# Spreading the first attention's values by whole rows, with other heads' columns cleared on GpSimd

### What does this kernel compute?

```python
h = einsum('bld,hd->blh', patches, W) + b              # 768 -> 192
q, k, v = (layernorm(h) @ W.T + b for each of q, k, v) # 12 heads of 16
q, k = rope(rmsnorm(q, g)), rope(rmsnorm(k, g))
scores  = einsum('bqhd,bkhd->bhqk', q, k)
pattern = square(scores / 16) * causal                 # 36 x 36, no softmax
z = einsum('bhqk,bkhd->bqhd', pattern, v)
h = h + z @ Wo.T
h = h + routed_lora_softmax_attention(layernorm(h))
```

### What was edited?

Each image's values are brought by one DMA of whole 192-column rows: a source access of stride zero writes every row to the three rows of its three heads. GpSimd then multiplies the tile by a 0/1 mask (`own_values`), and the value matmuls wait for that. The mask is a new input, loaded once. The clearing of `v1x` goes away. The ring that holds queries and keys shrinks from 16 to 15 images. The token matmuls name two PSUM views by turns, with a second issue counter; both views are bank 7. The lists of steps of every engine are arranged anew; `gather1`, `own_values` and the rest stand in other places, and some copies and squares change between ScalarE and VectorE.

```diff
-    QRING = 16 * S
+    QRING = 15 * S
...
+        vmask = sb("vmask", [KEYS, D])
...
-        ps_tok = banks[7][:, 0:D]
+        ps_tok = [banks[7][:, 0:D], banks[7][:, 0:D]]
...
             def gather1(g):
 
                 first, n = span(g)
-                if g == 0:
-                    sp.wait_ge(zeros_set, ZEROS)
                 if g >= NV:
                     sp.wait_ge(z1_done, g - NV + 1)
                 for t in range(first // P, (first + n - 1) // P + 1):
                     sp.wait_ge(v1_spilled[t % NW], 16 * (t // NW + 1))
-                for h, f in itertools.product(range(HH), range(2)):
-                    c = slice((f * HH + h) * 2 * DH, (f * HH + h + 1) * 2 * DH)
-                    sp.dma_start(v1x[g % NV][h:KEYS:HH, 0:n // S, c],
-                                 v1_rows[first:first + n, c].rearrange("(i j) e -> j i e", j=S))\
+                for i in range(n // S):
+                    at = first + i * S
+                    sp.dma_start(v1x[g % NV][:, i, :], v1_rows[at:at + S, :].unsqueeze(1).broadcast_to([S, HH, D]))\
                         .then_inc(v1_spread[g % NV], 16)
...
             def values1(g):
...
-                pe.wait_ge(v1_spread[g % NV], 16 * 2 * HH * (g // NV + 1))
+                pe.wait_ge(v1_own_set, g + 1)
                 pe.wait_ge(pat_set, g + 1)
...
+            def own_values(g):
+
+                if g == 0:
+                    pool.wait_ge(vmask_in, 16)
+                pool.wait_ge(v1_spread[g % NV], 16 * sum(GROUPS[k][1] for k in range(g % NV, g + 1, NV)))
+                rows = v1x[g % NV][:, 0:GROUPS[g][1], :]
+                nc.gpsimd.tensor_tensor(rows, rows, vmask[:, :].unsqueeze(1).broadcast_to([KEYS, GROUPS[g][1], D]),
+                                        ALU.mult).then_inc(v1_own_set, 1)
...
             for i in range(NV):
-                nc.gpsimd.memset(v1x[i][:, :, :], 0.0).then_inc(zeros_set, 1)
                 nc.gpsimd.memset(v2x[i][:, :, :], 0.0).then_inc(zeros_set, 1)
```

More of the change, by code:

```diff
@@ L226, in vit_tower @@
         v1_spilled = [sem(f"v1_spilled{i}") for i in range(NW)]
+        v1_own_set = sem("v1_own_set")
+        vmask_in = sem("vmask_in")
         v1_spread = [sem(f"v1_spread{i}") for i in range(NV)]
@@ L253, in vit_tower @@
         z2_below_set = sem("z2_below_set")
[L254 removed]
+        ZEROS = NV + 1
         PADS = 1
@@ new lines, in _ @@
+            spill1(2); spill1(3); load(7); load_o1(); gather1(2); load_last(); load(8); spill1(4); gather1(3)
+            load(9); gather1(4); spill1(5); gather1(5); spill1(6); gather1(6); spill2(0); load(10); load(11)
+            spill1(7); gather1(7); spill2(1); spill1(8); load(12); gather1(8); spill2(2); gather2(0); gather2(1)
+            spill1(9); gather1(9); load(13); gather2(2); spill1(10); gather1(10); spill2(3); spill2(4)
+            gather1(11); spill1(11); gather2(3); gather1(12); spill2(5); load(14); store(0); gather2(4)
@@ new lines, in _ @@
+            gather1(13); store(1); spill1(12); load(15); gather2(5); gather1(14); spill2(6); spill1(13)
+            load(16); store(2); gather2(6); store(3); spill2(7); gather2(7); load(17); gather2(8); spill2(8)
+            spill1(14); gather1(15); gather1(16); store(4); spill1(15); spill2(9); gather2(9); gather1(17)
+            store(5); spill2(10); gather2(10); spill1(16); gather2(11); gather1(18); gather1(19); spill2(11)
+            spill1(17); spill2(12); gather2(12); store(6); gather2(13); gather1(20); gather1(21); store(7)
@@ L383, in tokens @@
             def tokens(t):
[L384 to L387, removed]
+                if t % 2 == 0:
+                    after(h0_set, "tok")
+                    after(v2_copied, "qx")
+                    after(qk2_copied, "qx")
+                    after(h0_set, "tokb")
+                    issued["tok"] = t + 1
+                else:
+                    after(h0_set, "tok")
+                    after(v2_copied, "qx")
+                    after(qk2_copied, "qx")
+                    after(h0_set, "tokb")
+                    issued["tokb"] = t + 1
                 pe.wait_ge(x_in[t % NX], loads(t, NX))
@@ L391, in tokens @@
                         pe.wait_ge(tok_in[c // 2], 16 * (1 if c == 0 else 2))
-                    mm = nc.tensor.matmul(ps_tok, x_sb[t % NX][:, c, :], tok_w[:, c, :],
+                    mm = nc.tensor.matmul(ps_tok[t % 2], x_sb[t % NX][:, c, :], tok_w[:, c, :],
                                           start=(c == 0), stop=(c == CK - 1))
@@ new lines, in _ @@
+            begin_qk2(1); end_q2(1); end_k2(1); project_q1(8); project_k1(8); gate(2); output1(4); turn_qk1(6)
+            tokens(10); values1(6); scores1(7); turn_qk1(7); scores2a(0); scores2b(0); begin_qk2(2); turn_cat(2)
+            values1(7); turn_x2(3); scores1(8); end_k2(2); end_q2(2); turn_xn(9); turn_qk2(1); output1(5)
+            gate(3); project_q1(9); project_k1(9); turn_x2(4); scores2a(1); scores2b(1); turn_qk1(8); tokens(11)
+            values1(8); turn_prob(0); scores1(9); turn_qk2(2); turn_xn(10); turn_cat(3); values2(0)
@@ new lines, in _ @@
+            begin_qk2(3); end_q2(3); end_k2(3); turn_prob(1); scores2a(2); scores2b(2); turn_qk1(9); values2(1)
+            gate(4); project_q1(10); project_k1(10); turn_x2(5); output2(0); output1(6); turn_qk2(3)
+            scores1(10); turn_xn(11); values1(9); tokens(12); scores2a(3); turn_cat(4); scores2b(3)
+            turn_prob(2); begin_qk2(4); end_q2(4); end_k2(4); values2(2); turn_x2(6); project_q1(11); gate(5)
+            project_k1(11); output2(1); turn_qk2(4); output1(7); tokens(13); scores2a(4); scores2b(4)
@@ new lines, in _ @@
+            turn_prob(3); values1(10); turn_cat(5); turn_qk1(10); values2(3); turn_xn(12); output1(8)
+            begin_qk2(5); end_q2(5); end_k2(5); project_q1(12); project_k1(12); gate(6); turn_prob(4)
+            output2(2); scores1(11); turn_xn(13); turn_x2(7); tokens(14); turn_qk2(5); scores1(12); values2(4)
+            turn_cat(6); scores2a(5); turn_qk1(11); scores2b(5); project_k1(13); begin_qk2(6); end_q2(6)
+            end_k2(6); turn_x2(8); scores2a(6); project_q1(13); scores2b(6); turn_qk1(12); gate(7); values1(11)
@@ new lines, in _ @@
+            output2(3); scores1(13); turn_qk2(6); output1(9); tokens(15); turn_prob(5); scores2b(7); scores2a(7)
+            turn_prob(6); values2(5); values1(12); turn_xn(14); turn_cat(7); scores1(14); turn_qk1(13)
+            begin_qk2(7); end_q2(7); end_k2(7); project_k1(14); project_q1(14); gate(8); begin_qk2(8)
+            turn_qk2(7); output2(4); values1(13); values2(6); turn_x2(9); turn_xn(15); scores2b(8); turn_cat(8)
+            values1(14); scores2a(8); turn_prob(7); end_q2(8); end_k2(8); project_k1(15); project_q1(15)
@@ new lines, in _ @@
+            begin_qk2(11); turn_prob(10); values2(9); turn_qk2(10); output1(12); output2(7); scores1(17)
+            output1(13); turn_xn(17); turn_cat(11); scores2b(11); turn_qk1(16); scores2a(11); values1(17)
+            end_k2(11); end_q2(11); turn_x2(12); scores1(18); values2(10); scores2b(12); turn_qk2(11)
+            scores2a(12); gate(12); project_k1(17); values1(18); output2(8); scores1(19); turn_prob(11)
+            turn_cat(12); output1(14); begin_qk2(12); project_q1(17); turn_x2(13); end_k2(12); end_q2(12)
@@ new lines, in _ @@
+            scores2a(13); scores2b(13); turn_prob(12); gate(13); turn_qk2(12); output1(15); values2(11)
+            begin_qk2(13); scores2b(14); turn_cat(13); scores2a(14); turn_x2(14); values2(12); end_k2(13)
+            end_q2(13); turn_prob(13); output2(9); turn_qk1(17); begin_qk2(14); gate(14); values2(13)
+            scores1(20); turn_qk2(13); output2(10); values1(19); scores1(21); turn_cat(14); scores2a(15)
+            scores2b(15); turn_x2(15); end_k2(14); end_q2(14); values1(20); turn_prob(14); gate(15); output1(16)
@@ new lines, in _ @@
+            copy_prob(6); copy_cat(7); copy_z2(5); squares(14); copy_k1(13); copy_v2(7); copy_qk2(7)
+            copy_q1(13); copy_v1(14); square_qk(14); copy_z1(12); router_exp(8); copy_k2(7); copy_q2(7)
+            copy_z1(13); copy_x2T(9); copy_xnT(15); copy_cat(8); copy_z2(6); copy_qk2(8); copy_v2(8)
+            copy_z1(14); copy_v1(15); copy_prob(7); square_qk(15); exps(8); copy_k2(8); router_exp(9)
+            copy_q2(8); squares(15); copy_q1(14); copy_k1(14); copy_cat(9); copy_prob(8); copy_z2(7)
@@ new lines, in _ @@
+            copy_x2T(10); copy_v2(9); copy_qk2(9); exps(9); copy_k2(9); router_exp(10); copy_xnT(16); copy_q2(9)
+            squares(16); copy_z2(8); copy_cat(10); copy_k1(15); copy_z1(15); copy_q1(15); exps(10); copy_x2T(11)
+            square_qk(16); copy_v2(10); copy_v1(16); copy_qk2(10); copy_z1(16); copy_prob(9); copy_prob(10)
+            router_exp(11); copy_z2(9); copy_k2(10); copy_q2(10); squares(17); copy_xnT(17); copy_cat(11)
+            copy_k1(16); copy_q1(16); exps(11); copy_qk2(11); copy_x2T(12); squares(18); copy_z2(10)
@@ new lines, in _ @@
```

(116 more changed lines are left out.)

277 lines of the change are left out of this document (61 added, 216 removed).

### What does the profiler show before the change?

One profiled execution on the slowest core, in us unless ns is written; L12 is line 12 of the kernel. 1 busy time (PEld: TensorE's weight loads), 2 busy tenths in 40 slices (PEclk: granted clock), 3 DMA queues, 4 the chain that ended last, 5 costly groups with the idle time before them and its releaser, 6 DMA issues.

```text
span 307.0 us, 7422 instructions
## 1 busy us (share of the span) xinstructions
PE 281.0 (92%) x2250; PEld 269.0 (88%) x2250; DVE 221.5 (72%) x741; ACT 192.4 (63%) x553; POOL 164.5 (54%) x131
## 2 busy tenths in 40 slices
PE   5599889999999989999999999999999699997785
PEld 3589889999999989899989899999989599987774
DVE  2488978876879695778797878678987615787460
ACT  1328757755876763773975968676767646756641
POOL 5368979758668436552736473838348203232140
PEclk9799999999999995999999999999999958999895
DMA  5935322234223213102000223121102111102110
GB/s 182 340 127 136 92 58 63 64 81 119 55 45 76 66 32 79 35 4 49 13 28 28 61 82 85 33 57 37 42 22 60 31 20 41 36 13 49 38 42 26
DMA packets 43901, 19.52 MB, mean 64 GB/s; under 512 B 32605, under 2 KB 40989, under 8 KB 43864
## 3 DMA queue, kind: packets, MB, share of 16 engines
q1 hardware_dynamic: 42736, 18.32, 22.9%
q10 hardware_dynamic: 1128, 0.74, 0.8%
HBM read 13.73 MB, written 5.31 MB: 62 GB/s over the span
## 4 chain that ended last, share of the span: by engine, by line
PE 69%; DVE 9%; ACT 5%; issue 5%; SPq 5%; DMA 4%; POOL 2%; ACTq 0%; DVEq 0%
PE psum L373 11%; PE psum L392 9%; PE psum L592 7%; PE psum L638 7%; PE psum L477 6%; PE psum L461 6%; PE psum L652 3%; SPq L298 3%; PE psum L490 3%; DMA tok_b<-in_b_tok 2%; PE psum L561 2%; PE psum L563 2%; PE psum L565 2%; PE psum L564 1%; SPq L318 1%
## 5 line engine op out<-in xcount | busy, mean ns | idle before, releaser
L1298 POOL TENSOR_TENSOR rms<-ms,minus_half 128x24 f32<-128x24 f32 x18 | 75.5, 4197 | 4.7 <-DVE ms L1007 4.6
L1312 POOL TENSOR_TENSOR en<-en,rden 72x648 f32<-72x648 f32 (+1 forms) x22 | 27.4, 1243 | 44.2 <-DVE rden L1162 44.2
L392 PE MATMUL psum<-tok_w,x_sb 128*128 128x192 f32 x216 | 42.0, 347 | 7.2 <-DMA x_sb<-in_x_tiles 3.8
L392 PEld LDWEIGHTS psum<-tok_w,x_sb 128*128 128x128 f32 x216 | 37.4, 202 | 8.3 <-DMA x_sb<-in_x_tiles 4.3
L638 PE MATMUL psum<-prob,v2x 108*96 108x72 f32 x256 | 29.4, 271 | 3.8 <-DMA v2x<-v_rows 2.9
L638 PEld LDWEIGHTS psum<-prob,v2x 108*96 108x96 f32 x256 | 28.1, 186 | 4.7 <-issue 4.4
L592 PE MATMUL psum<-k2T,q 96*72 96x108 f32 x256 | 30.6, 267 | 0.4 <-issue 0.4
L779 ACT ACTIVATE k1T<-psum,hmask 96x256 f32<-96x256 f32 (+1 forms) x60 | 26.4, 557 | 5.2 <-PE psum L373 5.2
L1306 POOL TENSOR_TENSOR pat<-pat,keep 108x432 f32<-108x432 f32 (+1 forms) x22 | 24.5, 1113 | 9.3 <-ACT pat L786 9.2
L461 PE MATMUL psum<-q,k1T 96*108 96x72 f32 x256 | 28.3, 261 | 0.1
L461 PEld LDWEIGHTS psum<-q,k1T 96*108 96x108 f32 x256 | 27.1, 179 | 0.5 <-issue 0.5
(11 more groups left out here) (137 smaller groups left out, 780.8 us busy)
## 6 DMA issues: line engine op xcount, KB each, us to landing
x_sb<-in_x_tiles SPq DMA_DIRECT2D x17, 384.0 KB, 3.6
v_rows<-v SPq DMA_DIRECT2D x36, 96.0 KB, 1.7
v1x<-v_rows SPq DMA_DIRECT2D x120, 13.5 KB
v2x<-v_rows SPq DMA_DIRECT2D x120, 13.5 KB
out_h<-out_all SPq DMA_DIRECT2D x18, 96.0 KB, 1.7
z2T<-in_w_qkv SPq DMA_DIRECT2D x2, 356.0 KB
tok_w<-in_w_tok SPq DMA_DIRECT2D x3, 192.0 KB, 3.5
w_in<-in_w_qkv SPq DMA_DIRECT2D x2, 288.0 KB, 8.3
```

The lines of the kernel that those rows point to most:

```text
L392: mm = nc.tensor.matmul(ps_tok, x_sb[t % NX][:, c, :], tok_w[:, c, :], start=(c == 0), stop=(c == CK - 1))
L1298: nc.gpsimd.tensor_tensor(rms[t % NB][:, :], ms[t % NB][:, :], minus_half[:, :], ALU.pow)\
L1312: nc.gpsimd.tensor_tensor(en[g % NB][:, :, 0:n, :], en[g % NB][:, :, 0:n, :], rden[g % NB][:, :, 0:n].unsqueeze(3).broadcast_to([2 * S, CH ...
```

### How fast was the old version?

| | before |
|---|---|
| median of 2 runs | 309.29 us (308.71 to 309.87) |
| profiled execution, its span | 308.85 us, 307.0 us |
| mean granted TensorE clock | 0.95 |
| TensorE matmul busy | 281.0 us (92%) |
| VectorE busy | 221.5 us (72%) |
| ScalarE busy | 192.4 us (63%) |
| GpSimd busy | 164.5 us (54%), 131 instructions |
| DMA | 19.52 MB, 43,901 packets, 32,605 of them under 512 B |
| issues of `gather1` (`v1x<-v_rows`) | 132, median 760 ns |

### What was expected?

TensorE was taken as the bound, busy 281.0 of 307.0 us. Minus 2.9 us of stall, minus about 2 us of slow-clock matmuls, plus about 2 us of GpSimd waits: 309.3 becomes about 306.5 us, range 301.5 to 312.5.

### What happened to the run time?

The kernel now needs 3.8% more time.

The changed kernel takes 321.87 us (median of 11 runs, 318.48 to 325.73) against 309.20 us (10 runs) for the kernel before. The ratio is 1.0377, with a 95% interval from 1.0334 to 1.0420: slower by 3.8%. The profiled execution took 321.37 us, its span is 319.6 us.

What follows compares the result with a forecast made beforehand.

Steps and rivals of the forecast that it cites:

- The multiply's length: GpSimd's added multiply per group: 108x576 by elements about 1.5 us, some 32 us in all, less 2.3 us of cleared buffers.
- The gathers: First-attention gather issues on SyncE: 64 for 132, 68 times 0.78 us, some 53 us off its queue; bytes read rise threefold.
- the late stall: TensorE idling 2.9 us for the tile of a second-attention values gather, late in the chain of waits; forecast to go.
- slow matmuls: Twelve value matmuls behind that late gather take 2.16 us where 1.07 us is the later figure; about 2 us forecast saved.
- The lists and the ring: New issue order of every engine: a microsecond or two either way; the shorter ring adds splits for ScalarE.
- The price on GpSimd: Multiplies in front of head norms and masks that TensorE needs: about 2 us of new waits between 20 and 100 us.
- The strongest way to the other side: GpSimd limits 20 to 60 us, its added 6 to 7 us reach TensorE whole, late stall returns at another gather: about 314 us.

### Why was the prediction wrong?

The prediction was 306.5 us with a range up to 312.5, and the kernel takes 321.87 us. The main cause of the loss is that GpSimd's new multiply holds up VectorE: replaced by a power of equal length (30.4 us of GpSimd's time in all, for 30.5), it gave 306.50 us, with VectorE busy 222.4 us instead of 233.6. Left out altogether it gave 305.83 us. The whole, in shares of the time before, as three steps from one kernel to the next, which add up to the measured +3.8% by the way they are formed: the new lists and the shorter ring +0.8% (0.2 to 1.5), gathers by whole rows and what goes with them -2.0%, the multiply +5.0%. The last two are differences of two measured ratios, each known to about half a per cent.

- **The multiply's length.** Forecast at about 1.5 us each and 32 us in all from the causal mask's 1,113 ns by elements; measured 1,390 ns and 30.5 us. Right.
- **The gathers.** Forecast: 68 issues fewer at 0.78 us, the late stall of 2.9 us gone and about 2 us of slow matmuls with it, 4.9 us. With whole-row gathers and no multiply the kernel took 305.83 us, against 313.07 us for the same lists and ring with the old gathers; by the ratios that is a gain of about 6 us. The threefold reading, 3.6 MB more, did not undo it. The direction was right and the size near, but not for the reason given. The stall did go, to 0.6 us, but with the new lists and the old gathers it was already down to 0.9 us, and with new gathers and no multiply it was 1.3 us. So the gain of the gathers under these lists is not that stall, and where it lies stays open; that the sizes agree is in part luck. It was gone too in the kernel with the new gathers, the multiply and the old lists, so it can go without the new lists; but that kernel was slower in all, 324.58 us.
- **The lists and the ring.** The prediction gave them a microsecond or two either way. With the old gathers and no multiply they gave a ratio of 1.0084, some 2.6 us slower, near that. The ring of 15 images alone, in the kernel before, took 313.34 us.
- **The price on GpSimd.** This is the step that failed: "plus about 2 us of new waits on GpSimd between 20 and 100 us". The multiply cost about 15 us (321.87 us with it, 305.83 us without; 5.0% by the ratios), and in another way. The prediction priced GpSimd's time, as work in front of the head norms and masks. The run with powers in the multiply's place had GpSimd busy 71.97 of 80 us in that very stretch, more than the changed kernel's 67.52, and TensorE busy 74.89 us against 69.86. GpSimd's time by itself cost nothing that the runs can tell (ratio 0.9870 with the powers, 0.9881 with nothing in their place). What the prediction did not price was a second engine waiting while the multiply ran: of VectorE's steps in the norms, the rotation and the router that read SBUF alone, 13 started during a multiply and 12 came out late; of 35 that started during a power, four did. Another started just behind one of GpSimd's divisions, waited through two multiplies as well and took 4.58 us for 0.38 us of work.
- **The strongest way to the other side.** It gave 314 us, with the added multiplies between 20 and 60 us reaching TensorE whole and the late stall returning. The direction came true; neither mechanism did. With powers in the multiply's place GpSimd was busy 38.63 of the 40 us between 20 and 60 us, and the kernel took 306.50 us. The late wait for a second-attention gather was 0.6 us, and the losses go on to 200 us: TensorE idled 3.7 us between 150 and 200 us, against 1.1 us before.

How 11.2 us of VectorE (233.6 us busy with the multiply, 222.4 with powers) become 15 us: VectorE's list is in order, and its layer norm, head norm and router steps each gate a transpose on TensorE. Comparing the changed kernel with the one with powers, the span is 14.8 us longer (319.6 against 304.8). Of that TensorE's idle time is 7.9 us (36.5 against 28.6) and its busy time 6.9 us (283.1 against 276.2), for the same 2,250 matmuls. The second part is matmuls that take longer: twelve token matmuls took 3.26 us shortly after a pause of 2.46 us, with a granted clock of 0.62 from 152 to 156 us, and 1.95 us elsewhere. Over 150 to 200 us the granted clock was 0.90 in the changed kernel and 1.00 with powers (1.00 is the upper of its two levels, 2.4 GHz; the lower is 1.2 GHz).

Not all of TensorE's added idle time comes from VectorE. Its waits for tiles of the input were 3.8 us before and 7.1 us in the changed kernel, but also 5.4 us without the multiply and 5.9 us with powers, so most of that increase came with the rest of the change.

Could it have been seen ahead? The kernel before had the sign in its trace: its layer norm's 128x192 normalization had a median of 380 ns, a mean of 554 and a longest of 1,150 ns. That one, at 65.74 us, started 0.07 us after a causal mask of 1.10 us on GpSimd (min/median/max in ns):

```profile
L1071 DVE TENSOR_SCALAR xc<-h,mv,rstd x18: 363/380/1150, 46.3 to 274.0; 128x192 f32<-128x192 f32 x18
```

The Trainium skill, on the page "SBUF — State Buffer", section "SBUF: two separate sides", says that GpSimd shares a pair of ports with VectorE's instructions in a mode that uses two ports, and with those that have two SBUF inputs when GpSimd's own instruction reads SBUF; whichever starts first holds the pair for its whole instruction, and the other blocks. For elementwise steps of GpSimd over many columns this case agrees: a normalization of 0.38 us took 1.33 us beside a division of 1.28 us. It does not agree for powers of a few columns: beside one of 1.31 us a 128x192 normalization took 0.38 us, and 31 of the 35 steps that started during such a power were not held up.

### What carries over to other kernels?

Before elementwise work goes to GpSimd because that engine has room, compare minimum, median and maximum of VectorE's steps from SBUF to SBUF. In the kernel before, a longest of three times the median was the sign that GpSimd's steps were already holding some of them up, and the new multiplies held up more. How long such a step lasts does not give its price: 22 powers of 1.38 us cost nothing measurable here where 22 multiplies of 1.39 us cost 15 us. Whether that is because the powers touch 6 columns for 576, or because they are powers, was not tried. The half of a change that works should be timed apart from its price: whole-row gathers gained 2% under the new lists, and a way of clearing the columns that does not run on GpSimd over 576 columns would be the thing to look for (none was tried).

### What did the runs show of the hardware?

- One VectorE instruction waited through four instructions of GpSimd in a row (a division, two multiplies and a power of 128x1 between them), 4.58 us for 0.38 us of work; it did not get in between them. Longer powers held few such steps up, so why it did not start in the 0.54 us of that one stays open.
- Steps of VectorE's norms, rotation and router that read SBUF alone were late, by over 0.15 us, in 12 of 13 cases when they started during a multiply of 108x576 (1.39 us), and in 4 of 35 when they started during a power of 108x6 (1.38 us). Inside such a power a 128x192 normalization took its usual 0.38 us. One of the four exceptions, a 128x64 normalization that started 0.52 us before a power's end, took 1.65 us and ended with the causal mask behind it.
- A long power of GpSimd (128x24, 4.20 us) held up one of the 57 such steps that started during it in the changed kernel, and that one started 0.92 us before its end, with a mask behind it.
- In the changed kernel 25 of these steps took over 0.85 us, among them a copy of 128x2 (1.40 us, mean 346 ns); there were 18 in the kernel before, 18 without the multiply and 17 with powers in its place.
